# Table look-ups of a three-layer interaction kernel: one tile further ahead, and split into groups between GpSimd's low parts

**Profile.** One profiled execution on the slowest core, in us unless ns is written; L12 is line 12 of the kernel. 1 busy time (PEld: TensorE's weight loads), 2 busy tenths in 40 slices (PEclk: granted clock), 3 DMA queues, 4 the chain that ended last, 5 costly groups with the idle time before them and its releaser, 6 DMA issues.

```text
span 1311.9 us, 14520 instructions
## 1 busy us (share of the span) xinstructions
PE 1198.6 (91%) x3982; PEld 748.1 (57%) x3982; DVE 1129.5 (86%) x702; ACT 816.3 (62%) x904; POOL 982.2 (75%) x457
## 2 busy tenths in 40 slices
PE   3588999999999999999999999999999999999889
PEld 1255655555555555565555556655565656566556
DVE  2469989899889988999888899988888989999873
ACT  1337656667666666666656667666666676666564
POOL 6626878988888878888887888888879878875430
PEclk9879999999999999999999999999999999999899
DMA  7964555556665565566555655665565566652200
GB/s 184 225 160 104 123 117 132 137 111 136 150 140 118 118 146 121 115 146 150 128 118 125 143 114 131 146 148 117 120 137 128 113 142 150 145 124 62 49 7 1
DMA packets 65550, 163.23 MB, mean 124 GB/s; under 512 B 20865, under 2 KB 38305, under 8 KB 53250
## 3 DMA queue, kind: packets, MB, share of 16 engines
q1 hardware_dynamic: 55298, 160.45, 52.5%
q0 software_dynamic: 10240, 2.64, 2.2%
HBM read 158.67 MB, written 4.20 MB: 124 GB/s over the span
## 4 chain that ended last, share of the span: by engine, by line
POOL 63%; issue 20%; PE 10%; ACT 2%; DMA 2%; DVE 1%; SPq 0%; POOLq 0%; DVEq 0%; ACTq 0%
POOL parts_lo L318 36%; POOL gathered L328 28%; PE ps L735 4%; PE ps L739 2%; PE ps L740 1%; PE ps L741 1%; ACT parts_hi L828 1%; DMA gathered<-table,rows_sb 1%; DVE prod L538 1%; DMA x_rows<-gathered 1%; ACT ps L825 1%; DMA x_rep<-x_rows 0%; PE ps L791 0%; PE ps L793 0%; PE ps L792 0%
## 5 line engine op out<-in xcount | busy, mean ns | idle before, releaser
L538 DVE TENSOR_TENSOR prod<-x_spread,ps 128x2048 f32<-128x2048 f32 (+1 forms) x384 | 720.7, 1926 | 19.2 <-POOL parts_lo L318 8.8
L318 POOL TENSOR_TENSOR parts_lo<-prod,parts_hi 128x2048 fp32r<-128x2048 f32 x128 | 584.4, 4589 | 193.9 <-ACT parts_hi L828 193.4
L828 ACT ACTIVATE parts_hi<-prod 128x2048 fp32r<-128x2048 f32 (+1 forms) x224 | 397.3, 1786 | 291.6 <-DVE prod L538 255.1
L735 PE MATMUL ps<-prod,w_sb 128*128 128x512 f32 x1216 | 556.2, 599 | 9.4 <-ACT ps L825 4.8
L328 POOL DMA_INDIRECT gathered<-table,rows_sb x320 | 395.0, 1234 | 98.0 <-issue 86.3
L739 PE MATMUL ps<-parts_lo,w_hi 128*128 128x512 f32 x832 | 365.9, 440 | 47.2 <-POOL parts_lo L318 47.1
L735 PEld LDWEIGHTS ps<-prod,w_sb 128*128 128x128 f32 x1216 | 233.1, 192 | 243.5 <-issue 219.6
L740 PE MATMUL ps<-parts_hi,w_lo 128*128 128x512 f32 x832 | 325.9, 392 | 0.0
L741 PE MATMUL ps<-parts_hi,w_hi 128*128 128x512 f32 x832 | 325.7, 391 | 0.0
L545 DVE TENSOR_TENSOR parts_lo<-prod,parts_hi 128x1536 fp32r<-128x1536 f32 (+1 forms) x96 | 188.1, 1984 | 101.4 <-ACT parts_hi L828 101.4
L825 ACT ACTIVATE ps<-ps,b_sb 32x512 f32<-32x512 f32 (+1 forms) x384 | 247.2, 644 | 26.1 <-PE ps L741 15.5
(11 more groups left out here) (57 smaller groups left out, 194.3 us busy)
## 6 DMA issues: line engine op xcount, KB each, us to landing
x_spread<-x_rows SPq DMA_DIRECT2D x256, 256.0 KB, 5.3
x_rot<-x_rows SPq DMA_DIRECT2D x32, 768.0 KB, 7.9
x_rot<-x_rows SPq DMA_DIRECT2D x32, 576.0 KB, 5.1
x_spread<-x_rows SPq DMA_DIRECT2D x128, 128.0 KB, 5.4
x_rot<-x_rows SPq DMA_DIRECT2D x32, 256.0 KB, 8.4
x_rep<-x_rows SPq DMA_DIRECT2D x32, 192.0 KB, 2.8
x_rot<-x_rows SPq DMA_DIRECT2D x32, 192.0 KB, 5.2
gathered<-table,rows_sb POOLq DMA_INDIRECT x320
```

The source lines that it names most:

```text
L318: nc.gpsimd.tensor_tensor(parts_lo[:, i, 0:n, :], prod[:, slot(t, unit), 0:n, :], parts_hi[:, i, 0:n, :].bitcast(F32), ALU.subtract).then_ ...
L538: last = nc.vector.tensor_tensor(prod[:, slot(t, unit), c:c + m, :], left(c, m), right(c, m), ALU.mult)
L735: mm = nc.tensor.matmul(out_ps, w_native[:, c - native_first, :], prod[:, slot(t, unit), c - first, :], start=begin, stop=finish)
L828: return nc.scalar.activation(dst, src, ACT.Copy)
```

**Starting point.**

- time, median of 3 runs: 1312.25 us (1309.18 to 1314.74)
- the profiled execution's own time: 1313.71 us
- its span: 1311.9 us
- TensorE busy: 1198.6 us (91%)
- VectorE busy: 1129.5 us (86%)
- ScalarE busy: 816.3 us (62%)
- GpSimd busy: 982.2 us (75%)
- mean granted TensorE clock: 0.986
- chain that ended last: GpSimd 63%, issue 20%, TensorE 10%

**Reference program.**

```python
e = jnp.stack([tbl_0[ids[:, 0]], tbl_1[ids[:, 1]], ..., tbl_38[ids[:, 38]]], axis=1)   # (1024, 39, 16)
x0 = xk = e
for idx, (W, b) in enumerate([(w0, b0), (w1, b1), (w2, b2)]):                        # each (39, K, 128)
    z = relu(jnp.einsum('bhd,bkd,hks->bsd', x0, xk, W) + b[None, :, None])
    if idx != 2:
        xk = z[:, :64, :]
        direct.append(z[:, 64:, :])
    else:
        direct.append(z)
h = concatenate([concatenate(direct, axis=1).sum(-1), dense_ctx], axis=1)
h = maximum(h @ W_top1 + b_top1, 0.0)
h = maximum(h @ W_top2 + b_top2, 0.0)
y = h @ W_top3
```

**Patch.** GpSimd's ten look-ups of a turn stood as eight between 2d and 1b and two behind 1d. Now three stand behind 2b, three behind 2d, two behind 1b and two behind 1d, and they are for the tile one further ahead. SyncE writes a tile's rows at the start of its turn in place of behind the spread loads. ScalarE takes the high part of 1c before `copy_rep` in place of after it. TensorE takes 1s behind 1b in place of ahead of 1e. The last turns' look-ups are adjusted to this, and eight look-ups of tile 4 and two of tile 5 move to before the first whole turn.

```diff
-TAKEN = ["2c", "2b", "2a", "2s", "2d", "2e", "0b", "0a", "1s", "1e", "1b", "1d", "1a", "1c"]
+TAKEN = ["2c", "2b", "2a", "2s", "2d", "2e", "0b", "0a", "1e", "1b", "1s", "1d", "1a", "1c"]
...
-            EARLY = 2
+            BEGUN, THIRD, TWO_THIRDS = 2, 5, 8
...
-            gather(4, 0, 0, EARLY)
+            gather(4, 0, 0, SLOTS)
             low_parts(-1, "1b")
             low_parts(-1, "1d")
+            rows_free(5, 1)
+            gather(5, 1, 0, BEGUN)
 
             def turn(t, half, look_up=2):
 
                 low_parts(t, "2b")
+                if look_up > 0:
+                    gather(t + 5, 1 - half, BEGUN, THIRD)
                 low_parts(t, "2d")
                 if look_up > 0:
-                    gather(t + 4, half, EARLY, SLOTS)
+                    gather(t + 5, 1 - half, THIRD, TWO_THIRDS)
                 if there(t + 2):
                     low_parts(t, "1b")
+                if look_up > 0:
+                    gather(t + 5, 1 - half, TWO_THIRDS, SLOTS)
+                if there(t + 2):
                     low_parts(t, "1d")
                 if look_up > 1:
-                    rows_free(t + 5, 1 - half)
-                    gather(t + 5, 1 - half, 0, EARLY)
+                    rows_free(t + 6, half)
+                    gather(t + 6, half, 0, BEGUN)
 
             with pool.Fori(0, WHOLE - 4, 2) as t:
                 for half in range(2):
                     turn(t + half, half)
-            turn(TILES - 6, 0)
-            turn(TILES - 5, 1, look_up=1)
+            turn(TILES - 6, 0, look_up=1)
+            turn(TILES - 5, 1, look_up=0)
             turn(TILES - 4, 0, look_up=0)
...
             def turn(t, half, more=True):
+                if there(t + 4):
+                    write_x0(t + 4, half, more)
                 for letter in "qrp":
                     reload_spread(t, letter, half)
                 if there(t + 4):
-                    write_x0(t + 4, half, more)
                     reload_rotations(t, half)
...
                 if two and finish:
                     outputs2(t)
+                if one:
+                    high_parts(t, "1c")
                 if there(t + 4):
 
                     act.wait_ge(own_lo_ready, count(OWN_LOWS, t, "1s"))
                     copy_rep(t + 4)
-                if one:
-                    high_parts(t, "1c")
```

**Estimate beforehand.** No engine alone but a loop through four engines bounds the turn: 34.6 + 3.7 = 38.3 us, 0.55 us more, adds 15 us over 27 turns; the tail returns perhaps 1 or 2. Forecast 1326 us, range 1298 to 1342.

**Effect.** The kernel now needs 6.4% more time.

The changed kernel takes 1394.67 us (median of 4 runs, 1394.22 to 1396.35) against 1310.72 us for the kernel before, run beside it: 6.4% slower, ratio 1.064 with a 95% interval of 1.0609 to 1.0672. Its profiled execution has a span of 1394.5 us.

What follows compares the result with a forecast made beforehand.

Steps and rivals of the forecast that it cites:

- The first step: VectorE's middle turn: look-ups further ahead and 1c's high part before copy_rep take out 3.15 us, leaving 34.6 us.
- the loop through x_rep: Middle turn, four engines: late look-ups, ScalarE waits 4.57 us for x_rep, VectorE 3.15 us for 1c, then 2b, GpSimd again.
- 34.6 us: VectorE's middle turn of 37.8 us after its wait of 3.15 us for 1c is taken out.
- unstretched: GpSimd look-ups counted at 0.94 us and 0.30 us of issue each, 3.7 us for three.
- The second step: GpSimd between low parts of 2b and 2d: three look-ups add 3.7 us, as 0b needs 2d's ring buffer.
- the loop through 2b, 2d and 0b: 2b formed and rounded 4.4 us, low parts 9.2 us plus 3.7 us look-ups, VectorE from 0b to next 2b 20.9 us.
- the 38.3 forecast: Middle turn with handovers: 34.6 + 3.7 = 38.3 us, 0.55 us more than before.
- The sum: Middle turn 34.6 + 3.7 = 38.3 us, 0.55 us more; 27 such turns add 15 us.
- TensorE's wait for 1d: 1.52 us per turn, claimed not to shrink; if VectorE needn't wait for 2d, it goes in 27 turns: about 1271 us.
- the first loop: Loop through 2b, low parts with three look-ups, 0b and VectorE to the next 2b, forecast as the 38.3 us turn.
- The ramp's extra look-ups: Look-ups added before the first whole turn, claimed to fall into idle time.
- the tail: Last turns: one turn less of look-ups, giving back perhaps 1 or 2 us.

**Why the prediction was right about the direction and wrong about the size.**

The main cause of the 84 us is where GpSimd's look-ups now stand in the turn, and it has two parts, both in one loop through VectorE and GpSimd. Three look-ups between the low parts of 2b and 2d, 3.6 us, make VectorE's product 0b wait for the ring buffer of 2d. And VectorE's low part of 1c is held by GpSimd's low part of 1d, which two look-ups now push back by 2.4 us: it takes 4.98 us in place of 2.29. With the eight look-ups put back between 2d and 1b, and all else as changed, the kernel took 1277.25 us, faster than before.

1. The first step was that the change cuts the loop through x_rep, takes 3.15 us out of VectorE's turn "and leaves 34.6 us". The cut is right: ScalarE's wait of 4.57 us for x_rep and VectorE's of 3.15 us behind it are gone from the trace, and the kernel with the look-ups back in their places is 2.7% faster than the one before. But the step failed in its second half: the 34.6 us carried 1c's low part along at the 2.29 us that it took in its old place. With the 3.15 us ahead of it gone, and with 1d's low part pushed 2.4 us back by the two look-ups ahead of it, it falls into GpSimd's low part of 1d and ends 2.15 us after it. That is 2.7 us per turn that the sum did not have.

The trace of the kernel before already held the price of this collision. In the ramp GpSimd ends a pair of low parts at 70.91, and VectorE's low part of 1c, given out at 68.71, ends at 73.07, 2.16 us after it, after 4.36 us. In the middle turn a look-up given out beside VectorE's low part of 1c took 2.97 us in place of 0.94; the prediction counted its look-ups "unstretched" and did not ask what stretches them:

```profile
61.90 9.01 POOL L318 TENSOR_TENSOR parts_lo<-prod,parts_hi 128x2048 fp32r<-128x2048 f32 x2
...
68.71 4.36 DVE L545 TENSOR_TENSOR parts_lo<-prod,parts_hi 128x2048 fp32r<-128x2048 f32 x1
...
637.40 2.97 POOL L328 DMA_INDIRECT gathered<-table,rows_sb  x1 [0.30 <-issue]
```

2. The second step was that three look-ups, 3.7 us, come into the loop through 2b, 2d and 0b. This was right in mechanism and size. They take 3.6 us, 0b waits for 2d, and where nothing else is in the way (1d directly behind 1b, and the operation of 1c with one operand in PSUM) the turn measured 38.01 us against the 38.3 forecast, and the kernel 1320.5 us, 9 us above the kernel before where 15 were forecast. So the direction did not come by luck: what the prediction had in its sum makes the kernel slower by itself, though by 0.6% only.

3. The sum, then: 3.6 us of look-ups, plus 2.7 us of a held operation, less 3.15 us of a wait saved, is 3.15 us per turn and 85 us in 27 turns. In the traces the 27 turns together grew by 82.4 us (1018.0 to 1100.45 us), and 84 us were measured in all. The prediction had 0.55 us per turn and 15 us in all.

4. TensorE's wait for 1d was not to shrink. It grew, from 1.52 to 3.44 us per turn, and the granted clock of the stretch from 300 to 1050 us fell from 1.00 to 0.96, with matmuls of 0.63 us behind the wait. It was not what set the time of the changed kernel: with the product that reads PSUM in place of 1c's low part, and 1d no earlier in GpSimd's turn, the kernel fell to 1339.7 us. But a second loop lay close below, from TensorE's 1d over the buffer that 2e and 1b share to GpSimd's 1b, two look-ups and 1d. It set the time as soon as one part of the first was taken away: with no look-ups between 2b and 2d the turns were 37.6 us, and 39.1 to 39.3 in 13 of 27, where TensorE's granted clock fell to 0.50 for some 3.4 us; the first loop alone would have made about 37.1 (an estimate). The kernel took 1332.8 us.

5. The ramp's extra look-ups were to fall into idle time, and the tail was to give back 1 or 2 us. Both hold within a microsecond: the first whole turn's 2b product begins at 112.46 us, 111.57 before, and from the 28th whole turn's 2b product to the end of the span it is 181.6 us (1212.91 to 1394.5), 182.3 before (1129.59 to 1311.9).

That a VectorE operation is held by GpSimd was measured directly. Given out while GpSimd's low part of 1d ran, the operation took 4.98 us with two inputs in SBUF, and a product in its place with one input in PSUM took 2.28 us, with the same size and the same output. A subtraction with one input in PSUM is not held either: given out at 615.55 while GpSimd was at 2d's low part (614.15 to 618.74), it took 0.68 us, as all 64 of its kind did. The Trainium skill states it, in SBUF — State Buffer, section Who interferes with whom: "A DVE instruction with two SBUF inputs contends with a GpSimd instruction that reads SBUF", and one with at most one SBUF input, outside the two-port modes, does not. This case's trace agrees with both halves, 4.98 against 2.28 us.

**What to carry to other kernels.**

An operation's duration belongs to its place in the turn: when a change moves a VectorE operation with two SBUF inputs, look at what GpSimd does at the new place, and look through the old trace, ramp and tail too, for a place where the two already meet. Put such an operation where GpSimd has no long operation of its own, or give it a PSUM operand (that alone was worth 55 us here). Work that an engine has idle time for can still be in a loop: put it in the place where that engine waits (here behind 2d, ahead of 1b), not between two results that others wait for. And when one loop is shortened, work out the next one from the trace before counting the gain: here two edits were good for 55 and 62 us alone, where the first loop promised 73 and 98.

**What the runs showed of the hardware that was not expected.**

- A VectorE subtraction of 128x2048 with both inputs in SBUF stood still behind a GpSimd subtraction: given out 1.7 us into an operation of 4.55 us, it ended 2.15 us after that, close to its whole length alone (2.29 us). Where it was given out 0.76 us into the other it took 5.97 us, and given out 0.47 us ahead of the other's end (605.94 and 4.62 us, with no look-ups between 1b and 1d) 2.62 us. GpSimd's own operations kept 4.5 to 4.6 us throughout.
- The other way round, a look-up given out by GpSimd while VectorE was at such an operation took 2.83 us in place of 0.94 to 0.96 and ended 0.83 us after VectorE (602.43 and 601.60); given out while VectorE was at the product with one operand in PSUM it took 0.96.
- In the changed kernel, where TensorE waits 3.44 us for 1d in each turn, the granted clock from 300 to 1050 us was 0.96; with no look-ups between 2b and 2d, and waits of 2.4 us, it was 0.97; in the kernel before, with a wait of 1.52 us, and with no look-ups between 1b and 1d, with 1.1 us, it was 1.00. It did not fall behind every wait of the same length: with no look-ups between 2b and 2d it stayed at 1.00 behind a wait of 2.35 us (567.09) and was 0.50 for 3.4 us behind one of 2.38 us in the next turn (604.74). Why one and not the other is not shown.
